# A gated linear attention's decay projection: two thin weights applied in turn, in place of their product

**Profile.** How to read it: one execution, slowest core, us unless ns; L and a number is a source line. 1 busy time by engine, 2 the same in 40 slices (tenths; PEclk the granted TensorE clock), 3 DMA queues, 4 the chain that set the end, 5 groups by cost and what they waited for, 6 DMA issues and landing times. The chain is left out here.

```text
span 1089.5 us, 17725 instructions
## 1 busy us (share of the span) xinstructions
PE 950.6 (87%) x5414; PEld 589.8 (54%) x5432; DVE 713.5 (65%) x2533; ACT 551.2 (51%) x1066; POOL 370.8 (34%) x452
## 2 busy tenths in 40 slices
PE   6999698988999689989998998938777899994896
PEld 4756565655566367756756665523333456652442
DVE  4688433236886368864797323269987799974885
ACT  6622233324666666659312333236666555544893
POOL 3105778730000123322017787511111346531110
PEclk9999899998999799999899999967888899996998
DMA  9859978873441542114429888757410000000012
GB/s 321 323 196 307 174 187 204 202 185 119 153 156 39 207 151 97 77 33 155 174 68 161 193 220 181 130 184 215 155 39 1 1 0 0 1 1 0 22 57 78
DMA packets 79657, 140.74 MB, mean 129 GB/s; under 512 B 16304, under 2 KB 47392, under 8 KB 77472
## 3 DMA queue, kind: packets, MB, share of 16 engines
q1 hardware_dynamic: 64224, 117.57, 31.5%
q0 software_dynamic: 15360, 22.29, 13.6%
HBM read 82.17 MB, written 58.72 MB: 129 GB/s over the span
## 5 line engine op out<-in xcount | busy, mean ns | idle before, releaser
L737 POOL DMA_INDIRECT ffn_sums<-ffn0a_xT,ffn0a_into x40 | 62.7, 1568 | 19.0 <-issue 9.5
L737 POOL DMA_INDIRECT ffn_sums<-ffn0b_xT,ffn0b_into x40 | 62.6, 1564 | 16.2 <-issue 9.8
L2309 PE MATMUL main_ps_k<-dense_first_xb,main_w 128*128 128x512 bf16 x112 | 38.0, 411 | 17.6 <-ACT ffn1a_silu L2244 8.4
L2734 PE MATMUL main_ps_k<-mixing_first_xk,mixing_wk 128*128 128x512 f32 (+1 forms) x96 | 47.0, 613 | 4.2 <-POOL main_opened_mark L1980 4.2
L1798 DVE COPY_PREDICATED main_spare<-attn_attend_causal,attn_attend_ps_a 128x1024 f32<-128x1024 int32 x32 | 39.8, 1297 | 16.5 <-issue 13.4
L1193 DVE TENSOR_TENSOR ffn0a_h<-ffn0a_sg,ffn0a_ps_b 128x160 f32<-128x160 f32 x32 | 10.3, 322 | 56.6 <-ACT ffn0a_sg L1028 56.4
L1193 DVE TENSOR_TENSOR ffn0b_h<-ffn0b_sg,ffn0b_ps_b 128x160 f32<-128x160 f32 x32 | 10.3, 321 | 55.9 <-ACT ffn0b_sg L1028 55.8
L2739 PE MATMUL attn_ps_r<-mixing_first_xr,mixing_wr 128*128 128x512 f32 (+1 forms) x96 | 46.2, 604 | 0.0
L866 PE MATMUL ffn0a_ps_b<-ffn0a_early,main_x 128*128 128x160 f32 x256 | 41.7, 307 | 3.2 <-DMA main_x<-w_experts 3.2
L866 PE MATMUL ffn0b_ps_b<-ffn0b_early,main_x 128*128 128x160 f32 x256 | 42.4, 310 | 2.1 <-DMA main_x<-w_experts 1.7
L888 PE MATMUL ffn0b_ps_b<-main_x,ffn0b_h 128*32 128x256 f32 (+2 forms) x144 | 44.0, 407 | 0.0
(11 more groups left out here) (498 smaller groups left out, 2609.3 us busy)
## 6 DMA issues: line engine op xcount, KB each, us to landing
main_spare<-ffn_sums SPq DMA_DIRECT2D x28, 1024.0 KB, 5.4
main_x<-w_experts SPq DMA_DIRECT2D x16, 1536.0 KB, 8.4
ffn_sums<-main_lent SPq DMA_DIRECT2D x36, 512.0 KB, 5.8
ffn_sums<-main_x SPq DMA_DIRECT2D x28, 512.0 KB, 3.7
ffn_rows<-ffn0a_early SPq DMA_DIRECT2D x8, 512.0 KB, 9.5
main_spare<-ffn_sums SPq DMA_DIRECT2D x8, 512.0 KB, 4.6
ffn_rows<-ffn0b_early SPq DMA_DIRECT2D x8, 512.0 KB, 2.9
x_out<-main_x SPq DMA_DIRECT2D x8, 512.0 KB, 2.9
```

The lines of the kernel that those rows point to most:

```text
L737: g.indirect_dma_start(out=sums[:, :], out_offset=IndirectOffsetOnAxis(ap=into[:, at, j:j + 1], axis=0), in_=ys[:, n % NY, :], in_offset=N ...
L2309: ins = mm(ps[:], wt[:, k, m * P:(m + 1) * P], xb[:, p, k, :], start=k == 0, stop=k == KD - 1)
L2734: ins = mm(ps_k[0:rows, m % 2], wk[:, k, at:at + rows], xk[:, p, k, :], start=k == 0, stop=k == KD - 1)
```

**Starting point.**

| | us |
|---|---|
| time, median of 3 runs | 1090.64 |
| lowest and highest | 1082.33, 1096.71 |
| span of the profiled execution | 1089.5 |
| first and last start of a z product | 252.3, 349.7 |
| TensorE busy in the span | 950.6 (87%) |
| VectorE, ScalarE, GpSimd busy | 713.5, 551.2, 370.8 |

**Reference program.**

```python
q = x @ Wq                      # x: layer-normed tokens, (4096, 256); Wq: (256, 128)
k = x @ Wk * scaling
gk = jax.nn.log_sigmoid(x @ Wkg1 @ Wkg2 + bkg2) / NORM_GK   # Wkg1: (256, 16), Wkg2: (16, 128)
v = x @ Wv                      # (256, 256)
g = x @ Wg + bg                 # (256, 256)
gkc = jnp.cumsum(gk, axis=-2)   # within chunks of 128 tokens
qd = q * jnp.exp(gkc)
kd = k * jnp.exp(gkc[..., -1:, :] - gkc)
# and k * jnp.exp(-gkc)
```

**Modification.**

`w12` and the work that makes it are gone. For each block `make_low` multiplies the first thin weight by the normalised rows; the four tiles of 128 tokens go to four strips of 32 PSUM partitions, in one bank. ScalarE copies the 128x128 result (`keep_low`), and four products with 32 rows of contraction each, on four row tiles, give z in four PSUM banks; the second weight is loaded four times, once for each strip, and the padding rows and columns are set to zero. The low product of the next block is made between q and k of this one, and its copy stands behind the copy of the transposed rows and ahead of this block's exponentials. z's four banks share room with the transposes and with `kd`, which brings two waits on TensorE.

```diff
@@ GateWeights
-        self.w1 = lent[:, at:at + KD * LOW].rearrange("p (k n) -> p k n", k=KD)
-        self.w2 = lent[0:LOW, at + KD * LOW:at + KD * LOW + HK]
-        self.w12 = lent[:, at:at + KD * HK].rearrange("p (k n) -> p k n", k=KD)
+        self.low = lent[:, at:at + KD * QUAD + HK]
+        self.w1 = lent[:, at:at + KD * QUAD].rearrange("p (k n) -> p k n", k=KD)
+        self.w2 = lent[:, at + KD * QUAD:at + KD * QUAD + HK]
...
-        start(self.w2, w["a0_Wkg2"]).then_inc(self.landed, 16)
+        for t in range(BT):
+            start(self.w2[t * QUAD:t * QUAD + LOW], w["a0_Wkg2"]).then_inc(self.landed, 16)
@@ moe, GpSimd's start
+                    g.memset(low_zero, 0.0)
                     g.memset(zero, 0.0).then_inc(zero_set, 1)
@@ project
-        ps_t = sc.psum("ps_t", [P, KD, 512])
-        ps_z = sc.psum("ps_z", [P, 512])
+        ps_four = sc.psum("ps_four", [P, BT, 512])
+        ps_t, ps_z, ps_kd = ps_four[:, 0:KD], ps_four[:, 2], ps_four[:, 3].rearrange("p (t q) -> p t q", q=P)
+        ps_zs = ps_four[:, :, 0:P]
...
-        w1T = lnz[0:LOW, 0:KD * P].rearrange("p (k n) -> p k n", k=KD)
+        low = lnz[:, 0:P]
@@ ScalarE
-                    s.activation(z[:], ps_z[:], ACT.Identity, bias=b2[:, 0:1]).then_inc(z_kept, 1)
+                    s.activation(z.rearrange("p (t q) -> p t q", q=P), ps_zs, ACT.Identity, bias=b2[:, 0:1]).then_inc(z_kept, 1)
...
                     if following:
                         ln.act(following)
+                        keep_low(following)
                     act.wait_ge(last_made, b + 1)
...
+                def keep_low(j):
+                    (b, p, i) = j
+                    act.wait_ge(low_made, b + 1)
+                    after(act, logsig_made, b)
+                    s.activation(low, ps_z[:, 0:P], ACT.Copy).then_inc(low_kept, 1)
@@ TensorE
-                    pe.wait_ge(ln.xT_ready, b + 1)
-                    after(pe, absz_made, b)
-                    for k in range(KD):
-                        ins = mm(ps_z[:], w12[:, k, :], ln.xT[:, p, k, :], start=k == 0, stop=k == KD - 1)
+                    pe.wait_ge(low_kept, b + 1)
+                    after(pe, kd_kept, b - 1)
+                    for t in range(BT):
+                        rows = slice(t * QUAD, (t + 1) * QUAD)
+                        ins = mm(ps_zs[:, t], gw.w2[rows], low[rows, :], start=True, stop=True,
+                                 skip_group_check=True)
                     ins.then_inc(z_made, 1)
...
+                    pe.wait_ge(absz_made, b + 1)
                     if not isinstance(b, int) or b > 0:
                         turn_kd(b - 1)
...
                             ins = mm(ps_qk[:, n, :], wt[:, k, :], ln.xT[:, p, k, :],
                                      start=k == 0, stop=k == KD - 1)
+                        if n == 0 and following:
+                            make_low(following)
                     ins.then_inc(qk_made, 1)
+
+                def make_low(j):
+                    b, p, i = j
+                    pe.wait_ge(ln.xT_ready, b + 1)
+                    after(pe, absz_made, b)
+                    for k in range(KD):
+                        for t in range(BT):
+                            ins = mm(ps_z[t * QUAD:(t + 1) * QUAD, 0:P], w1[:, k, :],
+                                     ln.xT[:, p, k, t * P:(t + 1) * P], start=k == 0, stop=k == KD - 1,
+                                     skip_group_check=True)
+                    ins.then_inc(low_made, 1)
```

More of the change, by code:

```diff
@@ L477, in moe @@
 def moe(nc, name, x, con, w, table, sums, gathered, added, turn_no, spare, combine, head, arriving=None,
-        load_next=None, zero=None, ahead=None, next_table=None):
+        load_next=None, zero=None, low_zero=None, ahead=None, next_table=None):
     with Scope(nc, name) as sc:
@@ L1379 @@
 QUAD = 32
-LENT = 2 * KD * (HK + D) + KD * HK + 1 + KD
+LENT = 2 * KD * (HK + D) + KD * QUAD + HK + 1 + KD
+GATE_LOADS = 7 + BT
 class GateWeights:
@@ L1393, in __init__ @@
         at = 2 * KD * (HK + D)
-        self.w1 = lent[:, at:at + KD * LOW].rearrange("p (k n) -> p k n", k=KD)
-        self.w2 = lent[0:LOW, at + KD * LOW:at + KD * LOW + HK]
-        self.w12 = lent[:, at:at + KD * HK].rearrange("p (k n) -> p k n", k=KD)
-        at += KD * HK
+        self.low = lent[:, at:at + KD * QUAD + HK]
+        self.w1 = lent[:, at:at + KD * QUAD].rearrange("p (k n) -> p k n", k=KD)
+        self.w2 = lent[:, at + KD * QUAD:at + KD * QUAD + HK]
+        at += KD * QUAD + HK
         self.b2 = lent[:, at:at + 1]
@@ L1403, in load @@
         w, start = self.w, self.nc.sync.dma_start
-        for dst, src in ((self.w1, "Wkg1"), (self.wv, "Wv"), (self.wg, "Wg"), (self.wq, "Wq"), (self.wk, "Wk")):
+        for dst, src in ((self.w1[:, :, 0:LOW], "Wkg1"), (self.wv, "Wv"), (self.wg, "Wg"), (self.wq, "Wq"), (self.wk, "Wk")):
             start(dst, w["a0_" + src].rearrange("(k p) n -> p k n", p=P)).then_inc(self.landed, 16)
-        start(self.w2, w["a0_Wkg2"]).then_inc(self.landed, 16)
+        for t in range(BT):
+            start(self.w2[t * QUAD:t * QUAD + LOW], w["a0_Wkg2"]).then_inc(self.landed, 16)
         with self.nc.allow_non_contiguous_dma(reason="two bias vectors, features on partitions"):
@@ L1415, in project @@
     with Scope(nc, name) as sc:
-        ps_t = sc.psum("ps_t", [P, KD, 512])
-        ps_z = sc.psum("ps_z", [P, 512])
+        ps_four = sc.psum("ps_four", [P, BT, 512])
+        ps_t, ps_z, ps_kd = ps_four[:, 0:KD], ps_four[:, 2], ps_four[:, 3].rearrange("p (t q) -> p t q", q=P)
+        ps_zs = ps_four[:, :, 0:P]
         ps_qk = sc.psum("ps_qk", [P, 2, 512])
         ps_vg = sc.psum("ps_vg", [P, 2, 512])
-        ps_kd = sc.psum("ps_kd", [P, BT, P])
         ln.place(sc, ps_t)
@@ L1425, in project @@
         v_means = sc.sb("v_means", [P, KD, H])
-        w12 = gw.w12
         z = sc.sb("z", [P, BN])
         lnz = sc.sb("lnz", [P, BN])
-        w1T = lnz[0:LOW, 0:KD * P].rearrange("p (k n) -> p k n", k=KD)
+        low = lnz[:, 0:P]
         carry = sc.sb("carry", [P, BT, P])
@@ L1437, in project @@
         v_centred = sc.sem("v_centred")
[L1438 to L1441, removed]
+        low_made = sc.sem("low_made")
+        low_kept = sc.sem("low_kept")
         z_made = sc.sem("z_made")
@@ L1478, in first @@
                     vec.memset(carry[:], 1.0).then_inc(carry_set, 1)
-                    dve.wait_ge(weights, 8 * 16)
+                    dve.wait_ge(weights, GATE_LOADS * 16)
                     four = wv.rearrange("p k (h d) -> p k h d", d=DV)
@@ L1532, in work @@
                     after(act, cum_made, b)
-                    s.activation(z[:], ps_z[:], ACT.Identity, bias=b2[:, 0:1]).then_inc(z_kept, 1)
+                    s.activation(z.rearrange("p (t q) -> p t q", q=P), ps_zs, ACT.Identity, bias=b2[:, 0:1]).then_inc(z_kept, 1)
                     after(act, logsig_made, b)
-                    s.activation(lnz[:], ps_z[:], ACT.Abs, bias=b2[:, 0:1]).then_inc(absz_made, 1)
+                    s.activation(lnz.rearrange("p (t q) -> p t q", q=P), ps_zs, ACT.Abs, bias=b2[:, 0:1]).then_inc(absz_made, 1)
                     for n in range(2):
@@ L1566, in keep_kd @@
                     s.activation(kd[:, ds(b * BT, BT), :], ps_kd[:], ACT.Copy).then_inc(kd_kept, 1)
-                act.wait_ge(weights, 8 * 16)
-                act.wait_ge(w1_turned, 1)
-                s.activation(w1T, ps_kd[0:LOW, 0:KD, :], ACT.Copy).then_inc(w1T_kept, 1)
+                act.wait_ge(weights, GATE_LOADS * 16)
+                def keep_low(j):
[3 more added lines that the diff above has]
+                    s.activation(low, ps_z[:, 0:P], ACT.Copy).then_inc(low_kept, 1)
                 def first(j):
                     ln.act(j)
-                    act.wait_ge(w12_made, 1)
-                    s.activation(w12, ps_z[:, 0:KD * HK].rearrange("p (k n) -> p k n", k=KD), ACT.Copy)\
-                        .then_inc(w12_kept, 1)
+                    keep_low(j)
                 rounds(act, first, work, NB)
@@ L1625, in first @@
                 def first(j):
[L1627 to L1630, removed]
+                    pe.wait_ge(weights, GATE_LOADS * 16)
                     ln.pe(j)
[L1632 to L1636, removed]
+                    make_low(j)
                     pe.wait_ge(v_centred, 3)
@@ L2813, in macaron_kernel @@
                 (con_landed, x_landed, load_x, spare_set, start_spare_rows), gw.load, zero=lent[:, 0:BT * D],
+                low_zero=gw.low,
                 next_table=EXP_AND_LN)
```

**Estimate beforehand.** It took the cycle through VectorE and ScalarE, lengthened by the copy ahead of the exponentials, as the bound: about 2.0 us over seven blocks, 14 us, the start nothing, giving 1104 us, 8 times in 10 between 1090 and 1117.

**Effect.** Change in run time: +0.83%.

The changed kernel takes 1098.11 us (median of 17 runs; 1088.99 to 1102.08) where the kernel before, in 17 runs, takes 1088.81 us. The ratio is 1.0083, with a 95% interval of 1.0059 to 1.0108: slower by 9 us, within 2%. Its profiled execution has a span of 1096.4 us, against 1089.5 us before.

The account below looks back on a forecast made before the run.

Parts of the forecast that it names:

- almost no room: Projecting part: the cycle through VectorE and ScalarE's exponentials left a TensorE saving only 0.14 us of room per block.
- TensorE has no idle time in the projecting part: Projecting part before the change: TensorE is always busy, and one block of 512 tokens takes 13.35 us.
- the copy's place on ScalarE: ScalarE, each block: the low product's copy ahead of the exponentials moves them from 319.82 to between 321.5 and 323.1.
- The size of the delay: Exponentials, each block: delay less 0.14 us of room is 1.5 to 3.1 us, about 2.0 likeliest.
- The start of the low product: TensorE, each block: after normalised rows (317.61), transposes and q, the low product starts near 320.5.
- one size by seven blocks: Projecting part: a delay of about 2.0 us a block over seven blocks adds 14 us.
- the start: Start of the projecting part: one small copy is traded for another, put at nothing.
- one cycle beside TensorE's own list: Projecting part: a second cycle, through VectorE's multiply, rows and scan and ScalarE's exponentials, is nearly as long as a block.
- The way in which it would not have been slower: Each block: low product overlaps fourfold, rows come earlier, period stays at 13.2 us: 1090 us; no separate chance given.

**Why the prediction was right, and where it was too large.**

The main cause of the 9 us is the place of two new pieces of work, not their amount. The small first product that the change brings (the low product) is made for the next block between q and k of this one, and ScalarE's copy of it stands ahead of this block's exponentials, which so wait for a product that has nothing to do with them. With the copy moved behind the exponentials and the low product behind k, and nothing else changed, the kernel took 1088.33 us beside 1087.14 us for the kernel before (ratio 1.0006), where the change as it stands has a ratio of 1.0083.

- The prediction said that a saving on TensorE would find almost no room, as the cycle through VectorE and ScalarE was only 0.14 us shorter than the block. This held. Three kernels delayed the exponentials, and in each the steady block grew by the delay less 0.11 to 0.12 us: by 0.79 for 0.91 us (the kernel before, with a wait for q and one copy added on ScalarE), by 1.35 for 1.47 us (the change), by 3.08 for 3.19 us (the change with the low product behind k). The saving itself was smaller than it looks: the two small products took 1.0 us in place of 1.72, but q, k and v beside them took 0.4 us longer. With both pieces moved behind, where a block took 13.31 to 13.39 us against 13.35 before, it was TensorE's list that set the block again, as it waited 0.4 to 0.5 us for the copy; so that run does not test the room.
- It said that TensorE has no idle time in the projecting part. It read this from one stretch of a steady block. In the first two distances, 14.03 and 13.96 us, VectorE has one more addition, and TensorE waited 0.39 and 0.46 us for its rows before the change already.
- It said that the copy's place on ScalarE delays the exponentials, and with them the next block's rows. This held. From the end of the normalised rows to the exponentials there were 3.68 us in place of 2.21. With only a wait for q and a copy of that size put at this place into the kernel before, its block grew from 13.35 to 14.14 us. With the low product pushed behind k, the same distance became 5.40 us and the steady block 16.43 us.
- The size of the delay was the term that was off. The start of the low product was forecast well, 2.9 us after the rows' end, and was 2.80. It was then taken to last 0.5 to 2.1 us and the copy with its signals 0.5 us, an estimate for which it names no row, so that the block would grow by 1.5 to 3.1 us, about 2.0 likeliest. Measured were 0.57 us, and 0.31 us from the product's end to the exponentials; the steady block grew by 1.35 us, less than the low end. By these times the four column strips overlapped: sixteen 128-column instructions in 0.57 us are 0.036 us each, where q's four full-width ones of 512 columns took 1.72 us, so 0.107 us for 128 columns, 3.0 times as long.
- It multiplied one size by seven blocks and got 14 us; the time moved by 9 us. In the profiled execution the seven distances were not alike. The first multiply came 1.2 us later after the start of the projecting part, four distances grew by 1.35 us, two by 3.1 us, and the last gave back 1.8 us: 11.0 us for the part. That seven times 1.35 us is 9.5 us, close to the measured 9, is chance.
- It put the start at nothing, and this held. From the part's first transpose to the first multiply there were 19.3 us before the change and 19.0 with both pieces moved behind. The 1.2 us more in the change as it stands (20.5) come from the order: the kernel before with the wait and the copy added took 20.7.
- It did not see the clock. In each of the two long distances 1.7 us came from transposes and q at the lower granted clock (mean 0.61), behind a wait of 2.18 us on TensorE. With one more product put into TensorE's gap these distances were 15.43 in place of 17.11 us, yet the whole time, 1098.22 us, was no better than the changed kernel's 1098.11, so this is shown for the part and not for the total.
- It named one cycle beside TensorE's own list where there were two. With the copy alone moved behind the exponentials the block fell to 14.01 us, not to 13.35, since VectorE's multiplies read q and k from PSUM themselves, and k had moved behind the low product. The kernel then took 1091.67 us (ratio 1.0029). ScalarE's order hides this second delay as long as it is the longer one.
- The way in which it would not have been slower was a fourfold overlap, with rows that come earlier. The low product overlapped 3.0 times, but the rows did not come earlier: TensorE stood waiting for them, 1.45 us in each steady block.

**What to carry to other kernels.**

An engine that is busy all the time need not be the only bound: follow the loop from one block to the next through every engine, and compare its length with the block's before counting a saving. When work for the next block is pulled into this one, ask what stands behind it in each engine's list; here a copy of 0.28 us cost 0.7 us a block because of what it waited for, and moving it and its product a few lines took the loss away. It brought no gain, as the product, its copy and the second product then stood in a row with nothing between them to cover the copy. Nor is an engine's wait the place to look for its cause: here a further product in TensorE's gap left the steady block at 14.71 us, and moving the copy for which VectorE and TensorE waited in turn brought it to 14.01.

**What the runs showed of the hardware.**

The granted clock fell behind some gaps on TensorE of 2.18 to 3.53 us, short beside the work between them (14.70 - 1.45 = 13.25 us in a steady block of the changed kernel). Behind 1.45 to 1.48 us it stayed at 1.00 of the full clock, in four blocks of the changed kernel and in two of the kernel with its copy moved behind the exponentials. Behind 2.18 us it fell in both such blocks of the changed kernel (mean 0.61 over transposes and q, 0.50 at its lowest). In the kernel with only the low product moved behind k it fell behind 3.53 us in both blocks with such a gap (mean 0.72 and 0.75 over transposes, q and k), and behind 2.80 us it held in two blocks (1.00) and fell in two others (0.76) with the same work. Each fall made the next transposes and products 1.3 to 1.7 us longer.

The products beside those on column or row strips took longer than before the change. By starts, v took 3.56 us behind the second small product in place of 3.45 us behind the joined one. q and k took 1.81 and 1.92 us with the low product between them, and 3.53 us together with the low product behind them, where they took 3.44 us before.
